# Attention's maxima over 32 by 32 blocks turned by VectorE, with one transposition and one spread product per chunk

### Which function is being tuned?

```python
def _L1_gnn_ref(neuron_states, adjacency, Wq, Wk, Wv):
    NEG = -1e+30
    q = neuron_states @ Wq.T
    k = neuron_states @ Wk.T
    v = neuron_states @ Wv.T
    mask = adjacency.T
    scores = jnp.where(mask, q @ k.T, NEG)
    attn = jax.nn.softmax(scores, axis=1)
    attn = jnp.where(mask, attn, 0.0)
    return attn @ v
h = jnp.maximum(_layernorm(x, axis=-1), 0.0)
x = x + _L1_gnn_ref(h, adj, L1_gnn_Wq, L1_gnn_Wk, L1_gnn_Wv)
```

### What was edited?

Squares of 32 are turned and reduced on VectorE before TensorE transposes once.

VectorE turns `s_max` in 32 by 32 blocks into `s_turned`, and reduces each block along the free axis: `max_col` then holds for each of the 16 blocks of queries (a column) the maxima of each of the 4 groups of 32 partitions. TensorE transposes this 128 by 16 tile once, to 16 by 128; VectorE reduces the four groups to `max_row`, 16 by 32, limits it, and multiplies it into a 16 by 512 tile that holds row b of the maxima in the columns of block b and zero elsewhere. TensorE spreads it with one product of 16 rows of ones by 512 columns. The transposition on TensorE now waits for VectorE's reduction (`max_cols`).

```diff
+    QB = CH // 32
...
-    max_diag = cut([TC, P], F32)
+    max_spread = cut([QB, 32], F32)
...
+    cut.at = 50 * 1024
+    s_turned = cut([CH], F32)
...
-    max_col = sb("max_col", [P, TC], F32)
+    max_col = sb("max_col", [P, QB], F32)
+    max_row = sb("max_row", [QB, 32], F32)
...
-                if k == KT - 1 and not is0(c):
-                    dve.wait_ge(max_tr, c)
                 nc.vector.tensor_tensor(into, s_all[:, k, :], max_ps, ALU.max).then_inc(maxed, 1)
 
         def maxima(c):
+            dve.wait_ge(maxed, KT * (c + 1))
+            nc.vector.transpose(s_turned[:, :].bitcast(U32), s_max[:, :].bitcast(U32)).then_inc(max_flip, 1)
+            dve.wait_ge(max_flip, c + 1)
+            if not is0(c):
+                dve.wait_ge(max_tr, c)
+            nc.vector.tensor_reduce(out=max_col[:, :], in_=s_turned[:, :].rearrange("p (b i) -> p b i", b=QB),
+                                    axis=AX.X, op=ALU.max).then_inc(max_cols, 1)
             dve.wait_ge(max_tr, c + 1)
-            nc.vector.tensor_reduce(out=max_col[:, :], in_=max_b.rearrange("p (t k) -> p t k", t=TC),
+            nc.vector.tensor_reduce(out=max_row[:, :], in_=max_b[0:QB, 0:P].rearrange("p (g r) -> p r g", g=GR),
                                     axis=AX.X, op=ALU.max).then_inc(max_red, 1)
             dve.wait_ge(max_red, 2 * c + 1)
-            nc.vector.tensor_single_scalar(max_col[:, :], max_col[:, :], NEG_FLOOR, ALU.max).then_inc(max_red, 1)
+            nc.vector.tensor_single_scalar(max_row[:, :], max_row[:, :], NEG_FLOOR, ALU.max).then_inc(max_red, 1)
             dve.wait_ge(max_red, 2 * c + 2)
             if not is0(c):
                 dve.wait_ge(max_bc, c)
-            for t in range(TC):
-                nc.vector.tensor_scalar(max_diag[:, t, :], ident[:, :], max_col[:, t:t + 1], None, ALU.mult)\
-                    .then_inc(max_dg, 1)
+            nc.vector.tensor_tensor(max_spread[0:QB, :, :],
+                                    max_row[:, :].rearrange("p (a r) -> p a r", a=1).broadcast_to([QB, QB, 32]),
+                                    ident[0:QB, 0:QB].rearrange("p (b a) -> p b a", a=1).broadcast_to([QB, QB, 32]),
+                                    ALU.mult).then_inc(max_dg, 1)
...
         def transpose_max(c):
-            pe.wait_ge(maxed, KT * (c + 1))
+            pe.wait_ge(max_cols, c + 1)
             if not is0(c):
                 pe.wait_ge(shifted, KT * c)
-            for t in range(TC):
-                last = nc.tensor.transpose(max_b[:, t * P:(t + 1) * P], s_max[:, t * P:(t + 1) * P], ident[:, :])
-            last.then_inc(max_tr, 1)
+            nc.tensor.transpose(max_b[0:QB, 0:P], max_col[:, :], ident[:, :]).then_inc(max_tr, 1)
 
         def spread_max(c):
-            pe.wait_ge(max_dg, TC * (c + 1))
-            for t in range(TC):
-                last = nc.tensor.matmul(max_b[:, t * P:(t + 1) * P], ones[:, :], max_diag[:, t, :],
-                                        start=True, stop=True)
-            last.then_inc(max_bc, 1)
+            pe.wait_ge(max_dg, c + 1)
+            nc.tensor.matmul(max_b, ones[0:QB, :], max_spread[0:QB, :, :].rearrange("p b r -> p (b r)"),
+                             start=True, stop=True).then_inc(max_bc, 1)
```

More of the change, by code:

```diff
@@ L830, in layer1 @@
     t_done, t_rounded, t_split, t_copied, t_moved = sem("t_done"), sem("t_rounded"), sem("t_split"), sem("t_copied"), sem("t_moved")
+    max_flip, max_cols = sem("max_flip"), sem("max_cols")
     max_tr, max_red, max_dg, max_bc = sem("max_tr"), sem("max_red"), sem("max_dg"), sem("max_bc")
```

### Where does the old version spend its time?

The page is one execution under the profiler, slowest core; times in us unless marked ns, Lnnn a source line. Parts: engine busy times, 40 slices in busy tenths (PEclk is TensorE's granted clock), DMA queues, the critical chain, the costliest instruction groups (busy, mean ns, idle before and its releaser), DMA issues.

```text
span 1180.2 us, 19333 instructions
## 1 busy us (share of the span) xinstructions
PE 1089.3 (92%) x6929; PEld 704.4 (60%) x6929; DVE 893.1 (76%) x1492; ACT 507.8 (43%) x740; POOL 402.1 (34%) x329
## 2 busy tenths in 40 slices
PE   0569998999999999989999999999999999999988
PEld 0446686454454554456666666666666666666676
DVE  7989999999971107887787787787787787787763
ACT  1701312122122232065465465465465555555477
POOL 0700240222311200044344344444444434434456
PEclk9989999999999999999999999999999999999999
DMA  9443454453522101110020020010011011010010
GB/s 213 134 125 90 130 140 125 125 155 95 141 56 54 54 1 49 41 46 27 19 63 25 22 62 19 25 55 25 27 49 31 27 44 36 27 57 26 9 37 19
DMA packets 77131, 73.92 MB, mean 63 GB/s; under 512 B 4881, under 2 KB 71698, under 8 KB 77074
## 3 DMA queue, kind: packets, MB, share of 16 engines
q1 hardware_dynamic: 77074, 73.16, 22.9%
HBM read 47.98 MB, written 8.39 MB: 48 GB/s over the span
## 4 chain that ended last, share of the span: by engine, by line
PE 70%; DVE 17%; issue 5%; ACT 5%; POOL 2%; DMA 0%; DVEq 0%; ACTq 0%; POOLq 0%
PE banks L1143 23%; PE banks L687 11%; PE banks L1155 9%; PE banks L1159 9%; PE banks L1157 9%; DVE small L447 6%; PE banks L700 4%; PE banks L710 2%; ACT small L1077 2%; DVE big L476 2%; PE banks L733 1%; DVE adj_pair L458 1%; PE banks L1127 1%; DVE small L454 1%; POOL rows_a L382 1%
## 5 line engine op out<-in xcount | busy, mean ns | idle before, releaser
L912 POOL TENSOR_TENSOR small<-small 128x512 f16<-128x512 f32 x256 | 300.7, 1176 | 376.2 <-ACT small L1083 371.0
L1143 PE MATMUL banks<-small,h2t 128*128 128x512 f16 x1536 | 368.9, 380 | 10.2 <-ACT small L1067 4.7
L1077 ACT ACTIVATE small<-small,exp_bias,exp_scale 128x512 f32<-128x512 f32 x256 | 207.4, 810 | 267.8 <-DVE small L987 267.8
L687 PE MATMUL banks<-big 128*128 128x256 fp8e3 (+1 forms) x1408 | 241.3, 330 | 58.4 <-DVE big L476 58.4
L1155 PE MATMUL banks<-v_hi,small 128*128 128x257 f16 x1024 | 279.9, 273 | 3.7 <-ACT rows_b L1091 2.5
L1159 PE MATMUL banks<-v_hi,small 128*128 128x257 f16 x1024 | 279.5, 273 | 0.0
L1157 PE MATMUL banks<-v_lo,small 128*128 128x256 f16 x1024 | 279.1, 273 | 0.0
L953 DVE SCALAR_TENSOR_TENSOR big<-adj_pair,banks 128x512 f32<-128x512 uint8 x256 | 175.4, 686 | 122.8 <-PE banks L1143 120.6
L1143 PEld LDWEIGHTS banks<-small,h2t 128*128 128x128 f16 x1536 | 148.4, 98 | 155.6 <-DVE big L953 11.6
L687 PEld LDWEIGHTS banks<-big 128*128 128x128 f16 x1408 | 135.7, 97 | 157.4 <-issue 48.7
L987 DVE TENSOR_TENSOR small<-big,banks 128x512 f32<-128x512 f32 x256 | 173.0, 680 | 27.7 <-PE banks L1174 14.1
(11 more groups left out here) (112 smaller groups left out, 678.8 us busy)
## 6 DMA issues: line engine op xcount, KB each, us to landing
adj_pair<-in_adj SPq DMA_DIRECT2D x64, 256.0 KB, 2.8
adj_pair<-in_adj SPq DMA_DIRECT2D x22, 512.0 KB, 3.7
small<-adj_pair SPq DMA_DIRECT2D x88, 128.0 KB, 3.5
small<-in_adj SPq DMA_DIRECT2D x10, 512.0 KB, 3.7
small<-small SPq DMA_DIRECT2D x40, 128.0 KB, 3.5
h2t<-in_x SPq DMA_DIRECT2D x8, 512.0 KB, 10.5
rows_a<-in_x SPq DMA_DIRECT2D x8, 512.0 KB, 5.0
x_scratch<-rows_b SPq DMA_DIRECT2D x8, 512.0 KB, 3.9
```

The source lines that it names most:

```text
L687: last = nc.tensor.matmul(res_ps[c % 2][:, h, q], h_j[:, k, s, h * P:(h + 1) * P], chosen, start=(k == 0 and s == 0), stop=(k == KT - 1 an ...
L912: nc.gpsimd.tensor_tensor(p_lo[:, slot, :], p_32[:, slot, :], p_hi[:, slot, :], ALU.subtract)\
L1077: nc.scalar.activation(p_32[:, slot, :], p_32[:, slot, :], ACT.Exp, bias=exp_bias[:, :], scale=exp_scale[:, :])\
L1143: last = nc.tensor.matmul(qk_ps[turn(k) % QK_RING], h2t[:, h, s, k * P:(k + 1) * P], t_q[:, h, u, :], start=(n == 0), stop=(n == 5))
```

### How long did it take before?

| what | value |
|---|---|
| time, median of 3 runs | 1183.23 us (1181.19 to 1183.37) |
| the profiled execution's own time | 1181.98 us |
| its span in the profile | 1180.2 us |
| PE busy (TensorE matmul) | 1089.3 us, 92% |
| PEld busy (weight loads) | 704.4 us, 60% |
| DVE busy (VectorE) | 893.1 us, 76% |
| ACT busy (ScalarE) | 507.8 us, 43% |
| POOL busy (GpSimd) | 402.1 us, 34% |
| mean granted clock of TensorE | 0.991 of full speed |

### What did the forecast say?

TensorE was taken to bound the attention stage, busy 87.99 of 89.00 us. Six borders cost 5.1 us, the last about 0.4, the first may return 0.5: 5 us slower, 1188 us, range 1184.5 to 1191.5.

### What happened to the run time?

Change in run time: +0.44%.

The changed kernel takes 1187.46 us (median of 19 runs, 1184.64 to 1190.12) against 1181.87 us of the kernel before in the same comparison. The ratio is 1.0044, 95% interval 1.0031 to 1.0056: slower by 5.6 us.

The account below looks back on a forecast made before the run.

Parts of the forecast that it names:

- the spread: TensorE's spread of the maxima at a border: keeps its 512 columns, so its 0.89 us stays about the same.
- a border with the copy: Six borders where VectorE also copies t: each costs 0.8 to 0.9 us, 6 x 0.85 = 5.1 us slower.
- the last one: The last border, which has no copy of t: costs about 0.4 us.
- Queueing behind the copy: On VectorE at a border: turn queues behind the 0.69 us copy of t (from 944.93), starting at about 945.55.
- the stop: TensorE at the transposition: stands 1.1 us, from 945.92 until the column maxima come at about 947.0.
- an exposed weight load: On TensorE at a border: adds about 0.1 us to the cost.
- VectorE's later work: Small reduction, limit and 512-wide product (about 0.7 us) fit into TensorE's 2.64 us for two rows of values: no cost.
- The first border: Here TensorE waits on VectorE anyway; the change may give back 0.5 us.
- The saved transpositions: On TensorE at a border: four transpositions take 0.44 us, one needs about a quarter, a gain of 0.33 us.
- The strongest way to the other side: VectorE's turn and reduction take 0.4 us each, TensorE hardly stands: 8 x 0.3 us gained, 1180.8 us; faster 0.06.

### Why was the prediction right, and by which steps?

**The main cause.** The change puts VectorE's turn and reduction ahead of TensorE's transposition. TensorE reached the transposition about 1.1 us before the maxima were there, and took up the values behind it only afterwards; in a stage in which it was busy for 87.99 of 89.00 us before the change, that stop goes into the end. The trace of the changed kernel shows no weight load for 1.10 us ahead of the transposition's; the period of a chunk, from one last running maximum to the next, grew from 89.06 to 89.90 us. With the transposition alone moved one row of values later, behind the point where the maxima are ready, the time went from 1187.46 back to 1182.07 us, ratio 1.0001 (0.9985 to 1.0016) to the kernel before, and the period to 88.95 us. VectorE kept its added work in that kernel (899.2 us busy, 893.1 before the change), so that work by itself was not what was paid: where it stood was. Of the 0.84 us that a period lost, about 0.64 are this stop, net of what the single transposition saves, and 0.20 the new form of the spread: with the spread's 16 rows alone widened to 128, the period lost 0.64 us.

**Direction and size.** Forecast were 1188 us and a loss of 5 us; measured were 1187.46 us and 5.6 us. The prediction priced a border at 0.85 us with VectorE's copy of the next chunk's t and at 0.4 us without, from VectorE's queue against TensorE's position. Measured from the last running maximum to the first subtraction of the maxima, a border with the copy grew by 0.81 to 0.88 us, 4.95 us for all six (forecast: 5.1), and the last one by 0.41 us, from 5.80 to 6.21 us.

**Queueing behind the copy.** The prediction had the turn wait about 0.6 us for the copy of t, which comes ahead of it on VectorE. With the copy moved behind the reduction the idle time of TensorE fell from 1.10 to 0.62 us and the period from 89.90 to 89.42 us. So 0.48 us of a border's loss were this queue.

**Two terms were mis-sized and nearly cancelled**, so that the price of a border came out as close as it did is in part luck. The first is the stop, forecast at 0.85 us net of the saved transpositions. By TensorE's starts it costs 0.66: from the last product of values ahead of the transposition to the first one behind it pass 1.21 us after (949.46 to 950.67) and 0.55 us before (945.92 to 946.47). The forecast counted the stop from the moment at which the transposition's weights could be loaded; the product of values ahead of it still held the stream for its own step of 0.11 us, so the stream stood for 0.98 us and not 1.1. The forecast also added an exposed weight load of 0.1 us to the transposition's own step of 0.11; from the start of the transposition's weights to the next product of values only 0.12 us pass (950.55 to 950.67).

The second term is the spread, forecast to cost the same as before, since it has the same 512 columns. With 16 rows of weights its slot, from the last product of values ahead of it to the first behind it, is 1.26 us long, against 1.00 before. With 128 rows, 112 of them zero, the slot fell to 0.97 us, but the period by 0.20 us only; the time was 1185.07 us, ratio 1.0033 (1.0019 to 1.0047). About 0.1 us of the longer slot is not paid, because TensorE then waits less for ScalarE in the next chunk's scores: 0.60 us with 16 rows, 0.71 before the change, 0.72 with 128 rows. What the 16-row form pays shows in the rows of its slot: its weights start 0.20 us after the last product of values instead of beside it, and the weights of the next values come 1.06 us behind them (953.39 to 954.45), with 128 rows 0.54 us (951.64 to 952.18). The Trainium skill says in "TensorEngine Tiling (Array Packing)", section "Key Properties", that changing the tiling mode drains TensorE; idle time of the weight loads on both sides of the 16-row product, 0.21 us ahead of it and 0.76 us behind it, agrees with that. That the mode is what changes here, and not something else about 16 rows, no run here shows.

**VectorE's later work** (small reduction, limit and product) was forecast to fit between the transposition and the spread, and it does: it ends at 952.06 us, 1.13 us before the last product of values ahead of the spread starts (953.19).

**The first border** was forecast to give back 0.5 us. It took 0.31 us less (6.17 to 5.86 us), but the rest of the chunk behind it took 0.67 us longer, so the first chunk ended up 0.36 us worse. From 505 to 515 us, behind this border, the changed kernel ran at a granted clock of 0.72 and 0.94, the kernel before at 1.00 (see below); that this is the reason is not shown.

**The saved transpositions** are real but small: with the later transposition, the copy behind the reduction and the 128-row spread together, one step of 0.11 us replaced 0.44 us, yet the kernel took 1181.20 us, 0.9998 (0.9987 to 1.0010) of the time before. The chain from the transposition over VectorE's small reduction, limit and product to the spread is longer than the one row of values that TensorE then has to do, and the spread waits 0.26 us: 0.21 of the 0.33 us saved are lost again.

**The strongest way to the other side that the prediction gave**, a turn and a reduction of 0.4 us each, did not come: they took 0.71 and 0.69 us. The Trainium skill says in "VectorE: DVE Perf Modes", section "Rules for kernel authors", that a transposition of 32 by 32 blocks is fastest on VectorE. By itself that may hold, but no run here compares the two alone; here the four transpositions on TensorE cost 0.44 us of its stream, and the turn on VectorE 0.71 us with a reduction of 0.69 us that TensorE had to wait for.

### What carries over to other kernels?

Where an in-order engine sets the pace, ask of every instruction in its stream when its input is ready, not what the instruction costs: here a saving of 0.33 us per chunk was bought with a stop of about 1 us. Work moved to an engine with a lower busy share is free only if its result is ready when the pacing engine gets there, so move the consumer's place in the stream along with it, and look at what stands in the helper's queue just ahead. A border's cost is best read from two fixed instructions on either side of it: that difference matched the period of the loop within 0.03 us in six kernels, where the times of one kernel scattered by 3.5 to 8.5 us.

### What did the runs show of the hardware that was not expected?

A product with 16 rows of weights held TensorE's stream longer than the same product with 128: 1.26 against 0.97 us from the values ahead of it to the values behind it, at a granted clock of 1.00. Few columns of weights did no such thing: the transposition, with 128 rows and 16 columns of weights, took an ordinary step of 0.11 us where its input was ready (947.17 to 947.28 us, with the transposition one row of values later).

The granted clock after the first border came back at different times. TensorE had sat idle for 1.98 us ahead of the scores near 499.8 us in both kernels, and the granted clock then fell: 0.66 from 500 to 505 us in both, a mean of stretches at 1.2 and at 2.4 GHz. A longer idle time of 2.53 us ahead of 508.39 us did not bring it down in the kernel before: it was 1.00 on both sides. The windows view of the kernel before for the ten us from 505 us on (the granted clock is the third value from the end):

```profile
505.00:510.00 5.00, 2.32 (x14) 1.19 (x13) 4.06 (x8) 3.29 (x4) 0.48 (x1) 1.00 0.18 52
510.00:515.00 5.00, 3.75 (x17) 1.60 (x18) 3.84 (x8) 4.87 (x9) 3.23 (x4) 1.00 0.01 3
```

The same view and stretches of the changed kernel:

```profile
505.00:510.00 5.00, 2.47 (x6) 0.74 (x6) 4.54 (x8) 3.73 (x5) 0.96 (x1) 0.72 0.18 52
510.00:515.00 5.00, 4.76 (x22) 2.04 (x21) 3.66 (x7) 4.87 (x9) 3.23 (x4) 0.94 0.01 3
```

With the transposition one row later the first chunk's interval between last maxima was 89.11 us, with the 128-row spread 87.37, before 88.39: these differences, up to 1.7 us, come once per execution and do not follow what each kernel changed at the border. What decides when the clock comes back stays open here.
